# Another order of tasks on all five engines of a fused decoder block

## The edit

Every task stays the same, with its operands, waits and semaphores; the order of the tasks in the lists changes on every engine, and with it where a step begins, so many lags grow by one. VectorE's list goes one lag deeper (5 to 6), SyncE's two (6 to 8). Apart from the new beginning, the lists differ as follows. On VectorE `maxima` 0 to 3 stand between the layer-norm tasks, all before `ffn_quantise`, the three `rwkv_mix` are spread out, and `q_scaled` stands after them. On GpSimd `k_rope` precedes `q_newton`, and `rwkv_newton` precedes `rwkv_num` and `k_scale`. On TensorE the two halves of `attend` alternate, the first `hidden_transpose` stands among them, and scores 2 to 7 stand further apart. On ScalarE `power_q` comes after `context_copies`, and the gate weight (3) before them. The parts that are left out move in the same manner.

```diff
@@ -582,19 +582,19 @@

             def body(s):

-                if s[3]: q_newton(s[3][0])
-                if s[3]: k_rope(s[3][0])
-                if s[3]: k_newton(s[3][0])
-                if s[2]: rwkv_num(s[2][0])
                 if s[3]: k_scale(s[3][0])
                 if s[2]: rwkv_scaled(s[2][0])
-                if s[2]: rwkv_newton(s[2][0])
                 if s[4]: ln_scale(1, s[4][0])
                 if s[2]: ln_scale(0, s[2][0])
                 if s[1]: rwkv_den(s[1][0])
                 if s[0]: rwkv_dx(*s[0])
+                if s[2]: q_rope(s[2][0])
                 if s[5]: ln_scale(2, s[5][0])
-                if s[2]: q_rope(s[2][0])
+                if s[2]: k_rope(s[2][0])
+                if s[2]: q_newton(s[2][0])
+                if s[2]: k_newton(s[2][0])
+                if s[1]: rwkv_newton(s[1][0])
+                if s[1]: rwkv_num(s[1][0])

             schedule(pool, body, 5, warm)

@@ -744,6 +744,18 @@

             def body(s):

+                if s[5]: hidden_scaled(s[5][0], 0)
+                if s[5]: hidden_scaled(s[5][0], 1)
+                if s[5]: hidden_integers(s[5][0], 0)
+                if s[3]: q_transposed(s[3][0], s[3][1])
+                if s[4]: attention_transposed(s[4][0])
+                if s[3]: keys_blocked(s[3][0], s[3][1])
+                if s[1]: weight(s[1][0], 0)
+                if s[5]: hidden_integers(s[5][0], 1)
+                if s[1]: weight(s[1][0], 2)
+                if s[1]: weight(s[1][0], 1)
+                if s[4]: apply_attention(s[4][0], s[4][1])
+                tables("silu_and_others")
                 if s[2]: apply_rwkv(s[2][0], s[2][1])
...
                 tables("natural_log_exp_and_others")
-                if s[2]: power_q(s[2][0])
                 if s[3]: numerators(s[3][0], 0)
                 if s[3]: numerators(s[3][0], 1)
+                if s[1]: weight(s[1][0], 3)
                 if s[2]: context_copies(*s[2])
+                if s[2]: power_q(s[2][0])
                 if s[3]: numerators(s[3][0], 2)
-                if s[1]: weight(s[1][0], 3)
                 if s[3]: numerators(s[3][0], 3)
+                if s[5]: ffn_apply(*s[5])
                 if s[3]: numerators(s[3][0], 4)
                 if s[2]: power_k(s[2][0])
-                if s[5]: ffn_apply(*s[5])
                 if s[1]: reciprocal(s[1][0])
-                if s[4]: hidden_scaled(s[4][0], 0)
...
@@ -1014,51 +1014,38 @@

             def body(s):

-                if s[4]: attend(s[4][0], s[4][1], s[4][2], 0, 0)
-                if s[4]: attend(s[4][0], s[4][1], s[4][2], 0, 1)
-                if s[4]: attend(s[4][0], s[4][1], s[4][2], 1, 0)
-                if s[4]: attend(s[4][0], s[4][1], s[4][2], 1, 1)
-                if s[4]: attend(s[4][0], s[4][1], s[4][2], 0, 2)
-                if s[4]: attend(s[4][0], s[4][1], s[4][2], 0, 3)
-                if s[3]: q_transpose(s[3][0])
-                if s[4]: attend(s[4][0], s[4][1], s[4][2], 0, 4)
-                if s[4]: attend(s[4][0], s[4][1], s[4][2], 1, 2)
-                if s[4]: attend(s[4][0], s[4][1], s[4][2], 1, 3)
-                if s[4]: attend(s[4][0], s[4][1], s[4][2], 1, 4)
-                if s[5]: hidden_transpose(s[5][0], 0)
+                if s[4]: attention_transpose(s[4][0])
                 if s[3]: keys_transpose(s[3][0])
-                if s[4]: attention_transpose(s[4][0])
-                if s[5]: hidden_transpose(s[5][0], 1)
+                if s[5]: down(s[5][0], 0)
                 if s[4]: attention_out(s[4][0], 0)
                 if s[4]: attention_out(s[4][0], 1)
                 if s[2]: rwkv_out(s[2][0], 0)
-                if s[5]: down(s[5][0], 0)
-                if s[2]: rwkv_out(s[2][0], 1)
                 if s[3]: score(s[3][0], s[3][1], 0)
                 if s[3]: score(s[3][0], s[3][1], 1)
+                if s[2]: rwkv_out(s[2][0], 1)
+                if s[3]: score(s[3][0], s[3][1], 2)
                 if s[1]: rwkv_in(s[1][0], 1, 0)
+                if s[3]: score(s[3][0], s[3][1], 3)
                 if s[5]: down(s[5][0], 1)
...
                 if s[3]: maxima_transpose(s[3][0])
+                if s[4]: up_product(s[4][0], 2)
                 if s[4]: gate_product(s[4][0], 3)
-                if s[4]: up_product(s[4][0], 2)
                 if s[3]: shifted_halves(s[3][0], s[3][1], 0)
...
                 if s[0]: rwkv_in(s[0][0], 0, 1)
+                if s[3]: attend(s[3][0], s[3][1], s[3][2], 0, 0)
+                if s[3]: attend(s[3][0], s[3][1], s[3][2], 1, 0)
+                if s[3]: attend(s[3][0], s[3][1], s[3][2], 0, 1)
+                if s[3]: attend(s[3][0], s[3][1], s[3][2], 1, 1)
+                if s[3]: attend(s[3][0], s[3][1], s[3][2], 0, 2)
+                if s[3]: attend(s[3][0], s[3][1], s[3][2], 0, 3)
+                if s[3]: attend(s[3][0], s[3][1], s[3][2], 1, 2)
+                if s[3]: attend(s[3][0], s[3][1], s[3][2], 0, 4)
+                if s[4]: hidden_transpose(s[4][0], 0)
+                if s[3]: attend(s[3][0], s[3][1], s[3][2], 1, 3)
+                if s[3]: attend(s[3][0], s[3][1], s[3][2], 1, 4)
+                if s[2]: q_transpose(s[2][0])
+                if s[4]: hidden_transpose(s[4][0], 1)

             schedule(pe, body, 5, warm)
@@ -1317,59 +1317,59 @@

             def body(s):

-                if s[4]: maxima(s[4][0], 3)
-                if s[5]: ffn_gate(s[5][0], 0)
+                if s[2]: rwkv_r(s[2][0])
+                if s[6]: ffn_residual(s[6][0], 1, s[6][1])
                 if s[4]: maxima(s[4][0], 4)
                 if s[4]: maxima(s[4][0], 5)
-                if s[2]: rwkv_v(s[2][0])
+                if s[6]: ln_stats(2, s[6][0])
+                if s[2]: rwkv_state_1(s[2][0])
+                if s[5]: ffn_gate(s[5][0], 0)
+                if s[6]: ln_aggregate(2, s[6][0])
                 if s[4]: maxima(s[4][0], 6)
                 if s[4]: maxima(s[4][0], 7)
                 if s[5]: ffn_gate(s[5][0], 1)
-                if s[3]: q_squares(s[3][0])
                 if s[5]: ffn_hidden_max(s[5][0], 0)
                 if s[5]: ffn_gate(s[5][0], 2)
+                if s[3]: q_squares(s[3][0])
+                if s[2]: rwkv_v(s[2][0])
+                if s[2]: rwkv_current(s[2][0])
                 if s[1]: rwkv_mix(s[1][0], s[1][1], 0)
+                if s[2]: rwkv_den2(s[2][0])
+                if s[5]: ffn_gate(s[5][0], 3)
+                if s[5]: ffn_hidden_max(s[5][0], 1)
+                if s[5]: ffn_scale(s[5][0], 0)
+                if s[5]: ffn_scale(s[5][0], 1)
                 if s[1]: rwkv_mix(s[1][0], s[1][1], 1)
-                if s[5]: ffn_gate(s[5][0], 3)
-                if s[3]: q_scaled(s[3][0])
-                if s[5]: ffn_hidden_max(s[5][0], 1)
                 if s[3]: k_squares(s[3][0])
-                if s[5]: ffn_scale(s[5][0], 0)
-                if s[2]: rwkv_den2(s[2][0])
-                if s[5]: ffn_scale(s[5][0], 1)
+                if s[1]: rwkv_mix(s[1][0], s[1][1], 2)
                 if s[2]: rwkv_state_v(s[2][0])
                 if s[5]: ffn_scale(s[5][0], 2)
+                if s[3]: q_scaled(s[3][0])
                 if s[1]: rwkv_max(s[1][0])
                 if s[4]: normalise(s[4][0], 0)
                 if s[4]: normalise(s[4][0], 1)
                 if s[1]: rwkv_z(s[1][0])
+                if s[1]: rwkv_exponent(s[1][0], 2)
+                if s[2]: rwkv_output(s[2][0])
+                if s[5]: ffn_residual(s[5][0], 0, s[5][1])
                 if s[1]: rwkv_exponent(s[1][0], 1)
-                if s[2]: rwkv_output(s[2][0])
                 if s[1]: rwkv_exponent(s[1][0], 0)
-                if s[1]: rwkv_mix(s[1][0], s[1][1], 2)
                 if s[4]: attention_residual(s[4][0], s[4][1])
-                if s[1]: rwkv_exponent(s[1][0], 2)
                 if s[4]: ln_stats(1, s[4][0])
+                if s[3]: maxima(s[3][0], 0)
                 if s[4]: ln_aggregate(1, s[4][0])
-                if s[5]: ffn_residual(s[5][0], 0, s[5][1])
+                if s[3]: maxima(s[3][0], 1)
                 if s[2]: rwkv_residual(*s[2])
-                if s[3]: maxima(s[3][0], 0)
+                if s[3]: maxima(s[3][0], 2)
                 if s[2]: ln_stats(0, s[2][0])
+                if s[3]: maxima(s[3][0], 3)
                 if s[2]: ln_aggregate(0, s[2][0])
-                if s[3]: maxima(s[3][0], 1)
                 if s[4]: ffn_quantise(s[4][0], s[4][1], 0)
                 if s[4]: ffn_quantise(s[4][0], s[4][1], 1)
                 if s[4]: ffn_quantise(s[4][0], s[4][1], 2)
                 if s[4]: ffn_quantise(s[4][0], s[4][1], 3)
-                if s[1]: rwkv_r(s[1][0])
-                if s[5]: ffn_residual(s[5][0], 1, s[5][1])
-                if s[1]: rwkv_state_1(s[1][0])
-                if s[5]: ln_stats(2, s[5][0])
-                if s[1]: rwkv_current(s[1][0])
-                if s[3]: maxima(s[3][0], 2)
-                if s[5]: ln_aggregate(2, s[5][0])
-
-            schedule(dve, body, 5, warm)
+
```

(27 more changed lines are left out.)

## What the kernel has to compute

```python
r = sigmoid(xr @ Wr.T) * wkv(decay, first, xk @ Wk.T, xv @ Wv.T)   # xk, xv, xr: token mixes of x
x = layernorm(x + r @ Wo.T)
q = rope(rms_norm(x @ Wq.T)); k = rope(rms_norm(ctx @ Wk2.T)); v = ctx @ Wv2.T   # 16 heads of 16
x = layernorm(x + softmax(q @ k.T / 4) @ v @ Wo2.T)
h = silu(bitlinear(x, w_gate)) * bitlinear(x, w_up)                # 8-bit activations, ternary weights
x = layernorm(x + bitlinear(h, w_down))
```

## Baseline

| what | value |
|---|---|
| median of the runs | 1149.05 us |
| the profiled execution, span | 1147.4 us |
| PE (TensorE matmul) busy | 1010.2 us, 88% |
| DVE (VectorE) busy | 961.8 us, 84% |
| ACT (ScalarE) busy | 890.4 us, 78% |
| POOL (GpSimd) busy | 632.7 us, 55% |
| PE, DVE, ACT, POOL busy from 600 to 700 us | 95.01, 91.33, 84.16, 59.78 of 100 us |
| granted TensorE clock from 600 to 700 us | 1.00 of full speed |

### One profiled run, no edit

How to read it: one execution, slowest core, us unless ns; L and a number is a source line. 1 busy time by engine, 2 the same in 40 slices (tenths; PEclk the granted TensorE clock), 3 DMA queues, 4 the chain that set the end, 5 groups by cost and what they waited for, 6 DMA issues and landing times. The chain is left out here.

```text
span 1147.4 us, 21276 instructions
## 1 busy us (share of the span) xinstructions
PE 1010.2 (88%) x6434; PEld 749.6 (65%) x6466; DVE 961.8 (84%) x2345; ACT 890.4 (78%) x1654; POOL 632.7 (55%) x1145
## 2 busy tenths in 40 slices
PE   2548899999999999999999999999999999998774
PEld 2336676777776676677776676677776676676551
DVE  2785899998999999999999999998899999895543
ACT  4265788888888888888888888888888888886755
POOL 4364655555566655655565665555566665654300
PEclk7788999999999999999999999999999999998986
DMA  6001101111011111111001111111001111100000
GB/s 228 19 4 24 25 25 33 33 35 34 8 30 34 34 33 33 33 34 34 15 23 35 34 33 33 34 34 35 17 21 34 35 33 33 33 17 12 13 10 18
DMA packets 83109, 36.90 MB, mean 32 GB/s; under 512 B 54837, under 2 KB 82485, under 8 KB 82997
## 3 DMA queue, kind: packets, MB, share of 16 engines
q1 hardware_dynamic: 82997, 35.56, 11.6%
HBM read 24.62 MB, written 8.39 MB: 29 GB/s over the span
## 5 line engine op out<-in xcount | busy, mean ns | idle before, releaser
L500 POOL TENSOR_TENSOR veps<-mv,ln_eps 128x2 f32<-128x2 f32 x96 | 18.9, 197 | 266.1 <-DVE mv L1115 266.1
L945 PEld LDWEIGHTS pb<-v_blk,p_t 128*128 128x128 f32 (+1 forms) x1280 | 149.4, 193 | 9.7 <-ACT p_t L704 9.7
L945 PE MATMUL pb<-v_blk,p_t 128*128 128x51 f32 (+2 forms) x1280 | 152.7, 276 | 2.1 <-ACT p_t L704 2.1
L675 ACT ACTIVATE gate_silu<-pg,gate_scale 128x512 f32<-128x512 f32 x128 | 88.0, 687 | 57.4 <-PE pg L989 55.9
L704 ACT ACTIVATE p_t<-pb 128x512 f32<-128x512 f32 x160 | 90.8, 589 | 43.8 <-PE pb L925 25.4
L1300 DVE TENSOR_REDUCE m_pad<-pb 128x4 bf16<-128x308 f32 x256 | 114.3, 469 | 10.4 <-PE pb L900 10.3
L1237 DVE TENSOR_TENSOR hid<-gate_silu,pu 128x512 f32<-128x512 f32 x128 | 87.7, 685 | 24.6 <-PE pu L989 20.5
L615 ACT ACT_TABLE_LOAD x74 | 94.9, 1283 | 1.3
L1123 DVE SCALAR_TENSOR_TENSOR mix<-dx,vec,x_t 128x256 f32<-128x256 f32 x192 | 86.1, 508 | 5.7 <-POOL dx L557 5.7
L564 POOL TENSOR_TENSOR den_cur<-e_cur,bb 128x512 f32<-128x512 f32 x32 | 37.8, 1182 | 94.1 <-DVE bb L1179 94.0
L850 PE MATMUL pk<-mix,w_sb 128*128 128x256 f32 x256 | 71.8, 407 | 17.0 <-DVE mix L1123 8.8
(11 more groups left out here) (180 smaller groups left out, 2923.6 us busy)
## 6 DMA issues: line engine op xcount, KB each, us to landing
x_t<-xt SPq DMA_DIRECT2D x32, 256.0 KB, 2.8
x_tok<-x SPq DMA_DIRECT2D x32, 256.0 KB, 3.1
out<-outb SPq DMA_DIRECT2D x32, 256.0 KB, 3.4
ctx_t<-ctxt SPq DMA_DIRECT2D x32, 77.0 KB, 3.2
w_sb<-wts SPq DMA_DIRECT2D x8, 256.0 KB, 6.6
v_blk<-v_sb SPq DMA_DIRECT2D x128, 9.6 KB
hid<-wg SPq DMA_DIRECT2D x1, 1024.0 KB, 7.5
hid_int<-wu SPq DMA_DIRECT2D x1, 1024.0 KB, 9.7
```

The costliest lines, as they stand in the source:

```text
L675: sc.activation(gate_silu[:, u % 2, :], pg[:, :], ACT.Silu, scale=gate_scale[:, u // 2:u // 2 + 1]).then_inc(sil_ready, 1)
L945: last = mm(pb[j][:, c0:c0 + NHEAD[n] * VW], p_t[0:k, q, s, j * P:(j + 1) * P], v_blk[p][0:k, g, n, 0:NHEAD[n] * VW], start=q == 0 and s == 0,
```

## Forecast, written ahead of the run

The prediction took the length of a pipeline step, 32.21 us, to set the end. Its terms gave 0.4 to 0.7 us a step; 0.55 us over 32 steps is 18 us, so 1149 - 18 is about 1131 us, range 1104 to 1158.

## On the chip

Change in run time: +3.5%.

The changed kernel takes 1191.78 us (1187.12 to 1192.72, four runs) against 1149.26 us, the median of four runs of the kernel before: a ratio of 1.0353, with a 95% interval from 1.0331 to 1.0374. Ratios leave out a run that is more than 1.5% above the fastest of its kernel. The profiled execution has a span of 1190.4 us, against 1147.4 us. The mean granted TensorE clock of the span fell from 0.961 to 0.891.

The account below looks back on a forecast made before the run.

Parts of the forecast that it names:

- the step sets the end: Whole pipeline: a step retires one sequence in 32.21 us, so 32 sequences take about 1031 us, the ends the rest.
- The wait for the last maxima: TensorE waits 0.84 us a step for the last maxima; VectorE's new order should give back about half, 0.4 us.
- The gaps behind the attention: TensorE loses 0.46 us a step in the chain behind attention; a transpose and the down product there give back 0.3 us.
- VectorE's write of the scaled queries (qr): Moved away from GpSimd's key rotation, it saves 0.47 us of VectorE (1162 ns median, 692 ns shortest), little on the path.
- Together 0.4 to 0.7 us a step: Sum of the three terms near the path; with 0.55 us, 32 steps give 18 us.
- The way to a slower kernel: GpSimd's chain behind the reciprocal and late attend halves hold VectorE up 0.6 us a step: 1168 us; slower by over 0.3%: 0.21.
- No work is removed, so only these gaps and slowed instructions can shrink: Steady part, TensorE busy 95%, VectorE 91%: they can give back at most about 1.6 and 2.8 us a step.

## Looking back

### Why the prediction was wrong: the clock

It forecast 1131 us and 1191.78 us were measured, slower and outside the range up to 1158 us. The main cause is TensorE's clock. In 23 of 27 steady steps it falls to half (0.50, 1.2 GHz) for about 6.8 us, which makes a step 34.06 us long in place of the 31.80 us of the steps where it stays at 1.00 (2.4 GHz). That is 2.26 us times 23, 52 us, more than the whole loss of 43 us between the two profiled executions.

**What made it fall.** TensorE's trace has 40 entries of the attention products per step, matmuls of 34 or 51 columns. In the old order the four f32 transposes of q stood behind 24 of them. The change put them behind all 40, with the first transposes of the hidden layer behind 32, and the clock falls late in these 32 or just behind them. That this place matters is shown from both sides. With only the transposes of q moved ahead of the 40 in the old order, the kernel took 1168.86 us and the clock fell in 17 of 28 steps, where it had fallen in none. With two unused matmuls of 256 columns added behind 24 of the 40 in the new order, it took 1134.99 us, and with four unused transposes there 1137.32 us, both with a clock of 1.00 and steps of 31.80 us. Four matmuls of 34 columns at the same place, which take about as long as the two wide ones (0.89 and 0.94 us), left it at 1203.49 us. With the transposes of q alone moved back it took 1207.77 us; they then waited for their input in every steady step, mostly for 0.35 us. With this input also written earlier on VectorE, and no work added, the kernel took 1122.77 us, 2.5% less than before the change. The wait is the likeliest reason for the difference between these two runs, but it was not varied alone.

The Trainium skill, "TensorE: Matmul & The Clock Gate", Part 1, says that the clock is gated to one of two levels by how busy TensorE has been, and names idle gaps as what lowers it. The trace agrees on two levels, 0.50 and 1.00. It shows no idle gap before the fall: from 633 us, where the attention products begin, to 645 us TensorE's busy share is 1.00 in every microsecond. The ends of matmuls are modelled in that share, so it does not tell how much of an entry's time the array was at work.

**Step by step.**

- That the step sets the end was right: 27 steps carry 40.2 of the 43.0 us.
- The wait for the last maxima (0.84 us a step on TensorE) was to halve. Right and too small: it is no longer among the listed waits of TensorE's matmuls (20.9 us in 25 steps before), and its weight loads wait 4.8 us in 24 steps for it, where they waited 31.1 us in 25.
- The gaps behind the attention were to give back 0.3 us, by putting a transpose and the down product there. These two waits are no longer listed for TensorE's matmuls. But the transposes of q that now stand in the first gap came from the middle of the attention products: the prediction counted where the task went and not what it left.
- VectorE's write of the scaled queries (qr) was to be shorter by 0.47 us away from GpSimd's key rotation: right, 1162 to 692 ns.
- Together 0.4 to 0.7 us a step: right in size at full clock, where a step takes 31.80 us against 32.23 us, 0.43 us less. With the added wide matmuls that hold the clock the time is 1134.99 us, near the forecast. That the sum fits is in part luck: TensorE's gaps gave back more than was counted, and yet 0.94 us of added matmuls did not make the step longer, so those gaps are not what sets its length at full clock. What does was not settled.
- The way to a slower kernel that it named, GpSimd's chain behind the reciprocal holding VectorE up, did not come: VectorE has no wait for GpSimd among its listed ones, and it waits 29.2 us for the attention products from 200 to 1000 us, where it waited 42.0 us.
- The step that failed is "No work is removed, so only these gaps and slowed instructions can shrink". The sum that follows from it has terms for waits and for one VectorE instruction, and none for TensorE's clock: it took the durations of TensorE's matmuls as fixed, and a clock of 1.00 in the profile before as given. In its place the runs showed 23 of 27 steps with a fall of the clock, 2.26 us longer each. The clock had been held by the order that the change took apart.

**What stays open.** Why four of the 27 steps with the same order keep the clock, and why the transposes of the hidden layer behind 32 of the matmuls do not keep it up in most steps, was not settled. The length of the narrow run does not explain it alone: in the old order with the transposes of q moved ahead, all 40 follow each other, and the clock falls less often (17 of 28 steps) and mostly for half as long. That move costs 20 us, less than half of the 43 us, so the other moves of the new order seem to have a part in it, which was not taken apart. The wide matmuls and the transposes differ from the narrow ones in columns and in the number of weight loads that come with them; which of the two counts was not separated. Nor was it tried which other wide task would do.

### What to carry to other kernels

In this kernel a granted clock of 1.00 was a result of the order of TensorE's tasks, not a constant: before moving a wide matmul or a transpose, look at what it leaves behind, above all a long run of matmuls of few columns. A busy share of 1.00 does not show a fall of the clock; the granted clock by stretches of a microsecond does, and so does the same instruction taking nearly twice its time. A wide task put into such a run should have its input ready: with a wait of some 0.35 us in front of the moved transposes the clock still fell, and with their input written earlier it did not.

### What the runs showed of the hardware that was not expected

Work added to the busiest engine made the kernel faster, 1134.99 us against 1191.78 us, and the added time did not show in the step.

GpSimd can be held up for long beside VectorE. In the changed kernel the last product of the q norm, on 32 elements a row, takes 2160 ns in the mean from 200 to 1000 us, against 252 ns before. The timeline has one that starts at 329.32 us, with VectorE's mixes and the scan behind them, and ends with the scan:

```profile
329.32 2.16 POOL L495 TENSOR_TENSOR qrs<-qnt,qr 128x32 f32<-128x32 f32 x1
329.38 0.86 DVE L1123 SCALAR_TENSOR_TENSOR mix<-dx,vec,x_t 128x256 f32<-128x256 f32 x2
...
330.18 1.25 DVE L1188 TENSOR_TENSOR_SCAN aa<-e_old,ev 128x256 f32<-128x256 f32 x2
```

VectorE's scan ends at 331.43 us, GpSimd's product at 331.48 us, and these VectorE instructions read two tensors in SBUF each. In the run of 1122.77 us, where the scan stands later on VectorE, the same product takes 1043 ns in the mean. The Trainium skill, "GPSIMD Engine Reference", Specifications, says that GpSimd shares its SBUF interfaces with VectorE and contends with VectorE instructions that have two SBUF inputs. The trace agrees, with these numbers. VectorE's write of qr, which reads two tensors in SBUF too, goes the same way. It took 1162 ns at the median in the kernel before, beside GpSimd's key rotation on up to 256 elements a row; after the change, beside GpSimd products of 16 elements a row, it takes 692 ns. The timeline of the kernel before:

```profile
615.76 0.72 POOL L531 TENSOR_TENSOR ka<-k_sb,ka_t 77x256 f32<-77x256 f32 x1 [0.20 <-ACT v_sb L661]
615.87 1.16 DVE L1292 TENSOR_TENSOR qr<-qab,qrs 128x512 f32<-128x512 f32 x1
616.45 1.31 POOL L533 TENSOR_TENSOR kb<-k_sb,kb_t 77x128 f32<-77x128 f32 x2
```
